# Gate and up of seven tiles as seven products of quarters in place of eight

## The diff under test

Tiles 0 to 3 stay as they were, but for the order of tile 3's halves. In tiles 4 to 10 the product of [gate; up] (2 blocks of rows) by x (2 halves of k, 2 halves of tokens) is computed by the scheme of Winograd, with seven products of quarters of 6 matmuls each in place of eight. The sums of x's quarters are made once, on VectorE. The sums of the weights' quarters are made for each tile by GpSimd, four operations of 128x256, each of which needs the one before it; ScalarE and VectorE then split quarters and sums in two goes. Partial results are taken out of PSUM by ScalarE (`c1`, `c2`, `c3`) and added back by VectorE. The adapters of the up rows of half 1 are added a second time, negated. SBUF is laid out anew, the loads of the down stage's small tables move behind the last tile, `w_hi`, `w_lo` and `w_raw` become lists of slots, and the down stage projects the last two units inside its first product.

```diff
+SUMS = 4
+PLAIN = 2 * SUMS
+SUM_TILES = FT - SUMS
...
         @block.sync
...
-            load_w(4)
-            for j in range(5, FT):
+            load_sum_w(4)
+            for j in range(5, 7):
                 sp.wait_ge(w_loed, w_count(j - 3))
-                load_w(j)
+                load_sum_w(j)
+            for j in range(7, FT):
+                sp.wait_ge(p3_done, j - 3 - SUMS + 1)
+                load_sum_w(j)
+            sp.wait_ge(p3_done, SUM_TILES - 1)
+            load_wd(0)
+            sp.wait_ge(p3_done, SUM_TILES)
+            for p in range(PAIRS):
+                sp.dma_start(wl_raw[0:TAIL, p, :], w_tail).then_inc(wl_landed, 16)
+            load_wd(1)
...
         @block.gpsimd
...
+            def sum_quarters(j):
+                a11, a12, a22, a21 = (q_raw[j % 3][:, n] for n in range(4))
+                done = 4 * (j - SUMS)
+                pool.wait_ge(q_hied, j - SUMS + 1)
+                nc.gpsimd.tensor_tensor(a21, a11, a21, ALU.subtract).then_inc(s_made, 1)
+                pool.wait_ge(q_loed, j - SUMS + 1)
+                pool.wait_ge(s_made, done + 1)
+                nc.gpsimd.tensor_tensor(a22, a22, a21, ALU.subtract).then_inc(s_made, 1)
+                pool.wait_ge(s_made, done + 2)
+                nc.gpsimd.tensor_tensor(a11, a11, a22, ALU.add).then_inc(s_made, 1)
+                nc.gpsimd.tensor_tensor(a12, a12, a22, ALU.subtract).then_inc(s_made, 1)
+            for j in range(SUMS, FT):
+                sum_quarters(j)
+            pool.wait_ge(p3_done, SUM_TILES)
+            for p in range(PAIRS):
+                gather(wl_raw[KL:P, p, :], b_dn, rows[0:Q, p:p + 1], bd_landed)
...
         @block.scalar
...
+            def quarters(j):
+                ...
+                nc.scalar.copy(q_hi[w_slot(j)][:, :, :, :], q_raw[j % 3][:, 0:3, :, :]).then_inc(q_hied, 1)
+            def sums(j):
+                act.wait_ge(s_made, 4 * (j - SUMS + 1))
+                nc.scalar.copy(s_hi[w_slot(j)][:, :, :, :], q_raw[j % 3][:, :, :, :]).then_inc(s_hied, 1)
...
+            def first_sum(j):
+                act.wait_ge(p1_done, j - SUMS + 1)
+                ...
+                nc.scalar.copy(c1[j % 2], sum_ps[j % 2][0][:, :]).then_inc(c1_copied, 1)
+            def second_sum(j):
+                act.wait_ge(p6_done, j - SUMS + 1)
+                act.wait_ge(act_done, 2 * j)
+                nc.scalar.copy(c2[:, :], sum_ps[j % 2][0][:, :]).then_inc(c2_copied, 1)
+            def third_sum(j):
+                act.wait_ge(p7_done, j - SUMS + 1)
+                act.wait_ge(act_loed, 2 * j - 1)
+                nc.scalar.copy(c3[j % 2], sum_ps[j % 2][0][:, :]).then_inc(c3_copied, 1)
...
+            for j in range(SUMS, FT):
+                if j > SUMS:
+                    silu_sum(j - 1, 1)
+                first_sum(j)
+                if j + 1 < FT:
+                    quarters(j + 1)
+                if j > SUMS:
+                    act_sum(j - 1, 1)
+                second_sum(j)
+                if j + 2 < FT:
+                    b_part(j + 2)
+                if j + 1 < FT:
+                    sums(j + 1)
+                silu_sum(j, 0)
+                third_sum(j)
+                if j == FM:
+                    wd_part(0)
+                act_sum(j, 0)
+            silu_sum(FM, 1)
+            act_sum(FM, 1)
...
         @block.vector
...
+            for j in range(SUMS, FT):
+                if j > SUMS:
+                    add_sum(j - 1, 1)
+                    act_sum(j - 1, 0)
+                    times_up(j - 1, 1)
+                if j + 1 < FT:
+                    quarters(j + 1)
+                add_sum(j, 0)
+                if j > SUMS:
+                    act_sum(j - 1, 1)
+                if j + 2 < FT:
+                    b_part(j + 2)
+                add_up(j)
+                if j + 1 < FT:
+                    sums(j + 1)
+                if j == FM:
+                    wd_part(0)
+                times_up(j, 0)
+            add_sum(FM, 1)
+            act_sum(FM, 0)
+            times_up(FM, 1)
+            act_sum(FM, 1)
...
         @block.tensor
...
+            def product(ps, w, v, first=False, last=False):
+                for n, (a, b) in enumerate(((0, 0), (0, 1), (1, 0))):
+                    for k in range(2):
+                        mm_of = mm(ps[:, :], w[a][:, k, :], v[b][:, k, :], start=first and n + k == 0,
+                                   stop=last and n * 2 + k == 5, skip_group_check=True)
+                return mm_of
...
+            def sum_tile(j):
+                ...
+                pe.wait_ge(q_loed, n)
+                pe.wait_ge(act_done, 2 * j - 2)
+                product(ps_a, quarter[0], x_of(0, 0), first=True).then_inc(p1_done, 1)
+                product(ps_b, quarter[1], x_of(1, 0), first=True)
+                pe.wait_ge(b_stacked, j + 1)
+                adapt(ps_b, j, 0, 0).then_inc(p2_done, 1)
+                pe.wait_ge(s_loed, n)
+                pe.wait_ge(c1_copied, n)
+                ...
+                product(ps_a, w_sum_of(2), x_sum_of(2)).then_inc(p6_done, 1)
+                ...
+                product(ps_c, w_sum_of(1), x_sum_of(1), first=True)
+                pe.wait_ge(c2_copied, n)
+                ...
+                product(ps_a, w_sum_of(3), x_sum_of(3))
+                adapt(ps_a, j, 1, 1).then_inc(p7_done, 1)
+                project_act(2 * j - 2)
+                project_act(2 * j - 1)
+                pe.wait_ge(c3_copied, n)
+                product(ps_a, quarter[2], x_sum_of(4))
+                ...
+                adapt(ps_a, j, 1, 1, negated=True)
+                adapt(ps_a, j, 0, 1).then_inc(p4_done, 1)
+                pe.wait_ge(up2_made, n)
+                product(ps_c, w_sum_of(4), x_of(1, 1))
+                adapt(ps_c, j, 1, 0).then_inc(p3_done, 1)
...
-            pe.wait_ge(act_done, UNITS - 2)
-            down_main(0, 0, between=UNITS - 1)
+            pe.wait_ge(act_hied, UNITS - 1)
+            pe.wait_ge(act_loed, UNITS - 1)
+            down_main(0, 0, between=(UNITS - 2, UNITS - 1))
```

More of the change, by code:

```diff
@@ L57, in adaln_ffn @@
         room("act", 2 * FT * row)
-        room("weights", 7 * KT * 2 * P * 4)
+        room("x_sums", 2 * row)
+        room("weights", 8 * row)
         room("xraw", 2 * KT * HALF * 4)
@@ L61, in adaln_ffn @@
         room("adown", 2 * FT * P * 4)
-        room("temps", 3 * row)
+        room("temps", 5 * HALF * 4)
         room("mask", HALF * 4)
-        room("tails", PAIRS * H * 4)
-        room("bias", H * 4)
+        room("kept", 64)
         xt_hi = at("xt_hi", "tokens", [P, KT, NT], F32R)
@@ L102, in adaln_ffn @@
-        w_lo = at("w_lo", "weights", [P, 2, KT, 2, P], F32R, 2 * row)
-        w_raw = at("w_raw", "weights", [P, 3, KT, 2, P], F32, 4 * row)
-        wl_hi = at("wl_hi", "weights", [P, PAIRS, H], F32R)
+        rows = at("rows", "kept", [P, PAIRS + 1], U32)
+        lo_rows = at("lo_rows", "kept", [P, 1], F32, 32)
+        slot_at = [2 * row, 2 * row + 10 * 1024]
+        raw_at = [row, 7 * row, 0]
+        w_hi = [at(f"w_hi{n}", "weights", [P, KT, 2, P], F32R, o) for n, o in enumerate(slot_at)]
@@ new lines, in adaln_ffn @@
+        w_lo = [at(f"w_lo{n}", "weights", [P, KT, 2, P], F32R, o + row) for n, o in enumerate(slot_at)]
+        w_raw = [at(f"w_raw{n}", "weights", [P, KT, 2, P], F32, o) for n, o in enumerate(raw_at)]
+        q_hi = [at(f"q_hi{n}", "weights", [P, 3, 2, P], F32R, o) for n, o in enumerate(slot_at)]
+        s_hi = [at(f"s_hi{n}", "weights", [P, 4, 2, P], F32R, o + 3 * 1024) for n, o in enumerate(slot_at)]
+        q_lo = [at(f"q_lo{n}", "weights", [P, 3, 2, P], F32R, o + 7 * 1024) for n, o in enumerate(slot_at)]
@@ L106, in adaln_ffn @@
+        q_raw = [at(f"q_raw{n}", "weights", [P, 4, 2, P], F32, o) for n, o in enumerate(raw_at)]
+        s_lo = [at(f"s_lo{n}", "weights", [P, 4, 2, P], F32R, o) for n, o in enumerate(raw_at)]
         x_raw = at("x_raw", "xraw", [P, 2, KT, HALF])
-        res = at("res", "xraw", [P, NB, H])
+        xs_lo = at("xs_lo", "xraw", [P, 2, KT, HALF], F32R)
+        xs_hi = at("xs_hi", "x_sums", [P, 2, 2, HALF], F32R)
+        res = at("res", "x_sums", [P, NB, H])
         part = FM * P * 4
-        slots = (("xraw", 0), ("weights", 2 * row))
@@ L110, in adaln_ffn @@
[L110 to L113, removed]
+        slots = ("weights", "xraw")
+        wd_raw = [at(f"wd_raw{n}", p, [P, FM, P], F32) for n, p in enumerate(slots)]
@@ new lines, in adaln_ffn @@
+        wd_lo = [at(f"wd_lo{n}", p, [P, FM, P], F32R) for n, p in enumerate(slots)]
+        wd_hi = [at(f"wd_hi{n}", p, [P, FM, P], F32R, part) for n, p in enumerate(slots)]
+        zs_in = [at(f"zs_in{n}", p, [P, 2, H], F32, 2 * part) for n, p in enumerate(("xraw", "weights"))]
+        bias_t = at("bias_t", "xraw", [P, H], F32, 2 * part + row)
+        wl_raw = at("wl_raw", "weights", [P, PAIRS, H], F32, 4 * row)
+        wl_lo = at("wl_lo", "weights", [P, PAIRS, H], F32R, 4 * row)
```

(118 more changed lines are left out.)

147 lines of the change are left out of this document (88 added, 59 removed).

## What the kernel has to compute

```python
# x: (8, 128, 512) f32; idx picks one of 16 adapters of rank 16 for each of the 8 sequences
def lora_add(base, inp, A, B):
    t = einsum('bri,bni->bnr', A[0][idx], inp)
    return base + einsum('bor,bnr->bno', B[0][idx], t) * 0.5
gate = lora_add(einsum('bnh,fh->bnf', x, W_gate), x, A_gate, B_gate)     # F = 1376
up   = lora_add(einsum('bnh,fh->bnf', x, W_up), x, A_up, B_up)
act  = silu(gate) * up
down = lora_add(einsum('bnf,hf->bnh', act, W_down), act, A_down, B_down)
w    = (weight_q - zero_point) * scale                                   # int4, groups of 128
out  = x + einsum('bsi,oi->bso', down, w) + bias
```

## Baseline

| | |
|---|---|
| median of 3 runs | 237.76 us |
| the profiled execution: own time / span of its trace | 235.42 us / 233.2 us |
| granted TensorE clock | 1.00 |
| TensorE matmul / weight load busy | 98% / 83% |
| VectorE, ScalarE, GpSimd busy | 43%, 34%, 24% |
| share of TensorE in the chain that ended last | 97% |
| TensorE's waits in the whole span | 1.1 us and 0.3 us, both in the opening |
| busy in 90 to 120 us (units of gate and up): PE, DVE, ACT, POOL | 30.00, 13.56, 10.27, 0.00 us |

### Its profile

One profiled execution on the slowest core, in us unless ns is written; L12 is line 12 of the kernel. 1 busy time (PEld: TensorE's weight loads), 2 busy tenths in 40 slices (PEclk: granted clock), 3 DMA queues, 4 the chain that ended last, 5 costly groups with the idle time before them and its releaser, 6 DMA issues.

```text
span 233.2 us, 2871 instructions
## 1 busy us (share of the span) xinstructions
PE 229.2 (98%) x1130; PEld 194.4 (83%) x1130; DVE 100.1 (43%) x138; ACT 79.7 (34%) x120; POOL 55.4 (24%) x51
## 2 busy tenths in 40 slices
PE   7999999999999999999999999999999999999995
PEld 7889988888888888888888888888888888888885
DVE  3974879951334446443333122474611511102222
ACT  5762968832222335333321112671313301110000
POOL 3387778400000000000000000007980003930000
PEclk9999999999999999999999999999999999999999
DMA  6967976886302021000000000594500006401322
GB/s 199 398 172 200 299 249 178 231 209 232 108 0 90 0 67 71 0 0 3 0 0 0 0 3 0 152 381 167 169 11 0 0 3 195 165 0 48 115 111 91
DMA packets 9420, 25.15 MB, mean 108 GB/s; under 512 B 1408, under 2 KB 2304, under 8 KB 9280
## 3 DMA queue, kind: packets, MB, share of 16 engines
q1 hardware_dynamic: 7408, 18.88, 23.9%
q0 software_dynamic: 1568, 5.83, 9.0%
q10 hardware_dynamic: 432, 0.27, 0.4%
HBM read 22.62 MB, written 2.10 MB: 106 GB/s over the span
## 4 chain that ended last, share of the span: by engine, by line
PE 97%; DMA 1%; ACT 0%; DVE 0%; issue 0%
PE gate_ps L732 19%; PE up_ps L732 19%; PE gate_ps L807 11%; PE up_ps L807 11%; PE gate_ps L840 4%; PE up_ps L840 3%; PE td_ps L717 2%; PE td_ps L840 2%; PE gate_ps L741 2%; PE td_ps L756 2%; PE td_ps L758 2%; PE up_ps L741 2%; PE up_ps L745 2%; PE gate_ps L745 2%; DMA x_raw<-in_x_t 1%; PE gate_ps L717 1%
## 5 line engine op out<-in xcount | busy, mean ns | idle before, releaser
L537 DVE TENSOR_TENSOR actf<-up_ps,silu 128x512 f32<-128x512 f32 (+1 forms) x21 | 14.5, 690 | 58.6 <-ACT silu L392 58.6
L392 ACT ACTIVATE silu<-gate_ps 128x512 f32<-128x512 f32 (+1 forms) x21 | 12.5, 597 | 69.0 <-PE gate_ps L745 69.0
L340 POOL CAST wq_val<-wq_int 128x512 f32<-128x512 int32 x4 | 4.9, 1230 | 114.7 <-DVE wl_lo L647 114.7
L732 PE MATMUL gate_ps<-xt_hi,w_hi 128*128 128x512 f32 x72 | 19.6, 393 | 0.0
L732 PE MATMUL gate_ps<-xt_lo,w_hi 128*128 128x512 f32 x72 | 19.3, 389 | 0.0
L732 PE MATMUL up_ps<-xt_hi,w_hi 128*128 128x512 f32 x72 | 19.2, 389 | 0.0
L732 PE MATMUL up_ps<-xt_lo,w_hi 128*128 128x512 f32 x72 | 19.2, 389 | 0.0
L502 DVE SCALAR_TENSOR_TENSOR b_stack<-b_hi,lo_rows,b_raw 96x1024 fp32r<-96x1024 f32 x11 | 14.1, 1279 | 6.2 <-ACT b_hi L369 6.1
L543 DVE TENSOR_TENSOR act_lo<-actf,act_hi 128x512 fp32r<-128x512 f32 (+1 forms) x22 | 15.0, 684 | 2.7 <-ACT act_hi L397 2.7
L732 PEld LDWEIGHTS gate_ps<-xt_lo,w_hi 128*128 128x128 f32 x72 | 13.5, 188 | 3.0
L732 PEld LDWEIGHTS gate_ps<-xt_hi,w_hi 128*128 128x128 f32 x72 | 13.5, 188 | 3.0
(11 more groups left out here) (163 smaller groups left out, 458.5 us busy)
## 6 DMA issues: line engine op xcount, KB each, us to landing
w_raw<-in_w_gu SPq DMA_DIRECT2D x10, 512.0 KB, 5.0
wd_raw<-in_w_dn SPq DMA_DIRECT2D x4, 640.0 KB, 4.3
x_raw<-in_x_t SPq DMA_DIRECT2D x8, 256.0 KB, 4.3
zs_in<-in_zs SPq DMA_DIRECT2D x4, 512.0 KB, 5.2
res<-in_x SPq DMA_DIRECT2D x8, 256.0 KB, 4.0
out_y<-res SPq DMA_DIRECT2D x7, 256.0 KB, 2.0
wq_int<-in_wq SPq DMA_DIRECT2D x1, 1024.0 KB, 5.0
wl_raw<-in_w_tail SPq DMA_DIRECT2D x4, 192.0 KB, 7.7
```

The lines of the kernel that those rows point to most:

```text
L392: nc.scalar.activation(silu[0:m, u % 2, :], unit_ps[u][0][0:m, :], ACT.Silu).then_inc(silu_done, 1)
L537: nc.vector.tensor_tensor(actf[0:m, u % 2, :], unit_ps[u][1][0:m, :], silu[0:m, u % 2, :], ALU.mult).then_inc(act_done, 1)
L732: mm(ps[:, :], w[:, w_slot(j), k, g, :], v[:, k, cols_of(h)], start=n + k == 0, stop=False)
```

## A guess before measuring

TensorE was taken to bound the kernel: first new tile +1.2 us, five tiles +0.1 to +1.9, last tile saves 1.1, down stage +1.6. Together +1.8 to +3.6, taken as +2.0: 239.8 us, range 235.2 to 244.0.

## Timing with the edit

New time over old: 1.0594, so slower.

The kernel takes 250.45 us, the median of 4 runs (249.92 to 252.51); the kernel before, run beside it, 237.6 us. The ratio is 1.0594, 95% interval 1.0544 to 1.0645: slower by 6%. The profiled execution took 249.92 us, its span is 248.1 us. The two spans lie 14.9 us apart and the medians 12.85: the profiled execution of the kernel before, 235.42 us, was 2.2 us under its median.

What follows compares the result with a forecast made beforehand.

Steps and rivals of the forecast that it cites:

- 51 slots in place of 56, 11.68 us a tile, 8.0 us saved in seven: New tiles on TensorE: 51 slots of 512 columns, 0.229 us each, instead of 56; seven tiles would save 8.0 us.
- GpSimd's sums end 7.0 us after the tile's start, TensorE waits 1.1 us, 12.85 to 13.2 us a tile: Five new tiles: four GpSimd sums precede ScalarE's cast, silu and c3 (9.35 us); TensorE, there at 8.25, waits; +0.1 to +1.9 us.
- a possible 0.35 us more: New tiles: further meetings of GpSimd sums with VectorE may cost 0.35 us a tile more.
- stretched `q_lo`: New tiles: the first GpSimd sum meets VectorE's `q_lo`, and both end at 4.7 us; such a subtraction took 2.61 instead of 1.49.
- Without such meetings the time is about 235.0 us: Strongest opposite case: GpSimd and VectorE undisturbed, sums end at 6.2 us, five tiles take 12.1; faster by over 0.2% had chance 0.32.
- The first tile 14.0 us, the last saves 1.1: First new tile also has x's sums on VectorE, 14.0 us (+1.2); the last makes no next sums, saving 1.1 us.
- The down stage starts 1.6 us late: Down stage waits for `act_loed` of the last tile's first half, behind two VectorE operations of 0.69 us: +1.6 us.

## Review

### Why the prediction was wrong

The prediction forecast slower, 239.8 us (235.2 to 244.0); measured were 250.45. The direction held, and so did the mechanism inside the tiles, a wait for one copy. The size of that wait did not, and two costs were missing: late tables in the down stage, and the clock.

The main cause of the outcome is an order: ScalarE's queue held the copy c3, which frees a PSUM bank for TensorE's sixth product, behind the cast of the next tile's sums, and so behind GpSimd's four dependent sums. TensorE waited 11.1 us for that copy in six of the seven tiles that use the new scheme. With only the copy moved ahead of that cast in ScalarE's program, GpSimd left as it was, the kernel went from 1.059 to 1.004 times the time before, and a tile from 13.9 to 11.8 us. With the sums left out, or made by VectorE, a tile took 11.8 us too.

- "51 slots in place of 56, 11.68 us a tile, 8.0 us saved in seven": right. Without waits a tile takes 11.78 us, against 12.82 before.
- "GpSimd's sums end 7.0 us after the tile's start, TensorE waits 1.1 us, 12.85 to 13.2 us a tile": this is the first step that failed. A sum of 128x256 was put at 0.67 us and met VectorE once. Alone it takes 0.72 to 0.74; in a tile the four took 1.51, 1.05, 0.74 and 1.72 us and ended at 8.2, so TensorE waited 1.89 us and a tile took 13.9. (11.68 and 1.1 add up to 12.8, not 12.85; that is nothing beside the miss.) The three long ones each end 0.6 us after the end of a VectorE operation with two inputs in SBUF (`q_lo`, the low parts of the quarters; `act_lo`, those of an activation; `b_stack`, the adapters' rows). The prediction had seen such a meeting, and counted it for one sum and a possible 0.35 us more; the sums' chain is 5 us long and VectorE is busy for most of it. It had also stretched `q_lo`, after a row in which GpSimd had begun first (165.16 against 165.19 us) and VectorE's subtraction took 2.61 us in place of 1.49; here VectorE began first each time that a sum was held. The Trainium skill, "SBUF — State Buffer", section "Who interferes with whom", says that a VectorE instruction with two SBUF inputs contends with a GpSimd instruction that reads SBUF, that the first to issue has the shared ports for its whole length, and that a VectorE instruction with at most one SBUF input, outside the two-port modes, does not contend. The trace agrees on all three: `q_lo`, begun at 89.00 us, just before the sum at 89.05, took the 0.96 us that it takes with no sums on GpSimd, the sum ended 0.60 us behind it, and the 0.68 us addition from PSUM at 89.88 us ran inside that sum undisturbed.
- "Without such meetings the time is about 235.0 us": the terms given for it add up to 235.9. With no sums at all the kernel took 238.11 us in its one run, beside 236.05 for the kernel before, and with the sums on VectorE 1.0077 times the time before. The tiles did then save 7 us, but the down stage gave it back, which this way had not counted either.
- "The first tile 14.0 us, the last saves 1.1": 14.6, which is 0.6 more, and 11.8, so about 1.0 saved. "The down stage starts 1.6 us late": TensorE idled 1.4 to 1.6 us there, as said.
- Missing from the sum: the down stage's tables, the second step that failed, for they were put at nothing. Their loads were moved behind the last tile, and ScalarE waits for the gathered rows of B_down before it copies the projected activation; the rows landed 6.2 us after their issue, with the DMA engines about 0.9 busy or more. TensorE then waited 0.5 and 2.9 us. The second wait is the chain from the first half's tables to the second's (projection, masking, splitting), 4.1 us long; before the change the same chain began 8 us ahead of TensorE and cost nothing. The prediction took no term for it, although the diff shows that both the loads and the gather moved. With the projected activation copied ahead of that wait, alone, the kernel took 1.052 times the time before in place of 1.059. With c3 moved ahead as well it took 0.985, where c3 alone gave 1.004; the traces put only 1.6 us of that difference in the down stage. With 2 MB of other loads held back too until the gather had landed it took 0.976.
- Also missing: the clock. The granted clock was 1.00, which is 2.4 GHz, throughout before; 0.50 is the lower level, 1.2 GHz. After, it fell for 3 to 4 us in a tile (0.66 in 125 to 130 us, 1.6 us lost in that tile) and for about 7 from inside the 2.9 us wait on (0.50 in 175 to 180 us; the tail and the next ten matmuls took 2.6 us longer than before). In the traces of all five kernels with a 2.9 us wait there (this one, c3 moved ahead, the sums left out, the sums on VectorE, both orders changed) the clock fell at it, to 0.50 to 0.78 in a 5 us window; in the two with waits of 2.1 and 1.1 us it did not. It need not always fall: one of the four executions with both orders changed, 232.3 us, shows a mean clock of 1.00, though no trace shows its waits. The Trainium skill, "TensorE: Matmul & The Clock Gate", section "What's actually happening", says the gate follows how busy TensorE has lately been and knows just two levels; these rows agree. Why the fall in the tiles comes in one tile and not in its neighbours with the same 1.89 us wait, no run here tells. The kernel with the projected activation ahead of the tables had its fall in the first of the seven tiles instead, behind a wait of 2.63 us, and this one none behind 2.57 us in that place.

The misses in one sum, by the traces: the seven tiles took 96.4 us against 90.1 forecast (89.7 before, plus 2.0, less the 1.6 of the down stage's start), 6.3 us more. The down stage from its first matmul on took 7.0 us more than before, against none forecast: 3.5 of waits for the tables, 2.6 at the lower clock, 0.5 of projections that only moved there, and 0.4 that was not traced further.

### What to carry to other kernels

Fewer matmuls pay only if what feeds them and what frees their banks keeps up: write down, for one steady iteration, each engine's queue in order, and look for an operation that frees TensorE standing behind one that merely prepares the next iteration. Put a helper's work on GpSimd by its time among VectorE's SBUF operations, not by its time alone, and behind nothing that TensorE waits for. Where loads move to the end of a stage, ask what they share the queues with, what else waits on the same line for them, and which chain behind them was hidden only because it ran early.

### What the runs showed of the hardware

- A GpSimd sum of 128x256 in f32 took 0.72 to 0.74 us alone and 1.05 to 1.72 us where a VectorE operation with two SBUF inputs had begun before it; VectorE's `b_stack`, begun inside a sum, took 1.45 us in place of 1.28. The same sum takes 0.42 us on VectorE.
- In five traces a wait of 2.9 us, and in two single cases waits of 1.89 and 2.63 us, brought TensorE to the lower clock for some 3 to 7 us; waits of 2.57, 2.15 and 1.14 us, and seven more of 1.89 or 1.90, did not. In the kernel after the change it nearly doubled the price of the wait (2.6 us more behind 2.9).
- An indirect gather of 256 KB in four took 6.2 us from issue to landing (median of the four) in the kernel after, among 2 MB of other loads. With both orders changed it took 6.7, and 5.7 with those loads held back; the last rows were there 2.2 us sooner.
